# Last output adds of a state-space stage moved into the projection stage, and a layer norm's statistics split at tile 20 instead of 24

## The chip, the cores and the metric

The kernel runs on one Trainium2 chip, on 8 cores. Every core computes the first three layers of the model for all 4096 tokens; from the last attention on, each core works on its own 512 tokens as queries. Nothing is exchanged between cores. The metric is device time in microseconds of the slowest core, from launch to end.

## What is computed

The model has four pre-normalised residual layers. The change lies where the third meets the fourth:

```python
x = x + _L1_attn_ref(_layernorm(x), ...)     # state space
x = x + _L1_ffn_ref(_layernorm(x), ...)      # softmax attention, then experts

# state space
xi, z = jnp.split(x @ W_in, 2, axis=-1)
proj = xi @ W_xp                              # delta, B_raw, C_raw
h = scan of  a_t * h + (B_raw @ W_B) * xi,    a = exp(-exp(A_log) * softplus(delta))
y = (C * h + D * xi) * silu(z)
return y @ W_out

# first steps of the next layer
q, k, v = x @ Wq + bq, x @ Wk + bk, x @ Wv + bv
```

`_layernorm` needs the mean and the variance of every token over its 256 features, after the state-space output has been added to x.

## The kernel before

x stays in SBUF as `g.X`: 32 tiles of 128 tokens by 256 features. The engines' programs are written by hand, one per engine and stage; each runs in its written order, and semaphores join them. A stage ends when all its engines have ended, and then all go on to the next (a branch on each engine, L1603 after the state space, L2041 after the projections).

**State space** (`state_space`). 8 blocks (`NB`) of 512 tokens, 4 tiles (`TPB`) each; `END` is 7, the last. 512 inner features are 4 groups m of 128. For each block and group TensorE (PE) projects the inputs into PSUM `ps_m`, and makes B and C in `ps_p` (`parameters(b, m)`, L1684). VectorE (DVE) multiplies (`state_input`, L1857), scans (L1867), multiplies by C (`state_output`, L1872) and adds the skip (L1880). `parameters(b, m)` waits until DVE has read the previous group's B and C out of `ps_p` (`b_read`, `c_read`). ScalarE (ACT) does the activations and the high part of y (`yT_high`, L1774 and L1835), GpSimd (POOL) the gate (L1964) and the rest of y (`rest_of_outputs`, L1958). PE's `output(b - 1, tiles)` multiplies the y of the block before by W_out into `ps_t`; it waits for that rest. DVE adds it to x and takes `bn_stats` (L1887, L1892) behind groups 2 and 3.

Products are made from three passes, high by high, high by rest, rest by high (L104, L105, L106).

In the last block the output goes into `ps_m`, group by group k, as y comes: `last_output(k)`, 12 matmuls each. The last group's gate and rest are on DVE (L1939, L1942). Behind `last_output(3)` DVE adds the four last tiles and takes their statistics (L1948, L1952), twice one add of two tiles and two `bn_stats`.

The next layer's norm: `layer_stats(g, st, t0, t1)` gives three pieces for the tiles t0 to t1: seven small DVE instructions (`variances`, L172 to L179), a square root on ACT (`roots`, L183) and five on DVE (`inverses`, L189 to L193), with a semaphore wait between any two; `negative_shift` (L200) is one more. `EARLY` is the tile up to which this is done in the state space (24 before): variances behind block 6, roots behind the last gate on ACT, inverses behind group 1 of block 7.

**Projections** (`project_keys_values`). 9 turns i over `SEQ` = blocks 0 to 6, "own", block 7; OWN is 7. ACT normalises the next block but one (`norm`, L2160), takes the turned inputs out of PSUM (L2168), and makes `rest` and the high `parts` of the keys (L2197, L2199). DVE makes the rest of the turned inputs (L2119), of the keys (L2093) and of the weights (L2124), moves the values (L2100), and picks its core's own queries out of x, mean and rstd (`select_own`, L2112, L2114), ending with `norm_own` (L2086). PE turns (L2215), makes keys into `ps_k` and values into `ps_v`. The keys of turn i wait for ACT's `high_ready` of turn i-1.

The last tiles' statistics are finished here: variances behind turn 1, roots behind turn 2, inverses and shift behind turn 3. ACT's `norm(b)` waits on `g.shifted` for the blocks from `EARLY` on; before, that is block 6, normalised in turn 4.

Of the kernel before, what the change touches and what calls it, by code (L numbers as in the profile page):

```python
# [9 lines left out]
ALU = mybir.AluOpType  # L10
# [1537 lines left out]
def state_space(nc, g, a):  # L1548
# [3 lines left out]
    with Scope(nc, "ssm") as st:  # L1552
# [14 lines left out]
        ps_t = st.ps("t", [P, KD, BLK])  # L1567
        ps_m = st.ps("m", [P, NI, BLK])
        ps_p = st.ps("p", [P, 2, BLK])
# [14 lines left out]
        END = NB - 1  # L1584
        EARLY = (NB - 2) * TPB

# [16 lines left out]
        with nc.Block() as block:  # L1603
# [234 lines left out]
            def _(dve):  # L1838
# [70 lines left out]
                for b in range(NB):  # L1909
                    more = b < END  # L1910
                    for m in range(NI):
                        state_input(b, m)
                        scan(b, m)
                        if b == 0 and m == 0:
                            rest_of_inputs(1)
                        if m == 1 and b + 2 < NB:
                            rest_of_inputs(b + 2)
                        if m == 2 and more:
                            rest_of_bc(b + 1)
                        if m == 3 and more:  # L1920
                            step(b + 1)
                        state_output(b, m)
                        skip(b, m)
                        if m >= 2 and 0 < b < END:
                            add(b - 1, m - 2)
                            statistics(b - 1, m - 2)
                        if b == END and m == 1:
                            sum_inverses(dve)
                            negative_shift(dve, g, 0, EARLY)
                        if b == END and m == 2:  # L1930
                            add(END - 1, 0)
                            statistics(END - 1, 0)
                    if b == END - 1:
                        dve.wait_ge(early_done, 1)
                        sum_variances(dve)
# [8 lines left out]
                statistics(END - 1, 1)  # L1944
                for pair in range(TPB // 2):
                    t = END * TPB + 2 * pair
                    dve.wait_ge(o_ready, t + 2)
                    dve.tensor_tensor(g.X[:, t:t + 2, :], g.X[:, t:t + 2, :], ps_m[:, 2 * pair:2 * pair + 2, 0:D],  # L1948
                                      ALU.add).then_inc(x_done, 1)
                    dve.wait_ge(x_done, END * 2 + pair + 1)  # L1950
                    for j in range(2):
                        dve.bn_stats(g.six[:, t + j, :], g.X[:, t + j, :])  # L1952

# [52 lines left out]
def project_keys_values(nc, g, a, k_parts, q_parts):  # L2006
# [10 lines left out]
    with Scope(nc, "pj1") as st:  # L2017
# [7 lines left out]
        ps_k = st.ps("k", [P, KD, BLK])  # L2025
        ps_v = st.ps("v", [P, TPB, BLK])
        w_high, w_rest, x_rest = st.sem("w_high"), st.sem("w_rest"), st.sem("x_rest")
# [10 lines left out]
        v_moved = st.sem("v_moved")  # L2038
        EARLY = (NB - 2) * TPB
        variances, roots, inverses = layer_stats(g, st, EARLY, NT)  # L2040
        with nc.Block() as block:  # L2041
# [36 lines left out]
            def _(dve):  # L2078
# [42 lines left out]
                def rest_of_weight(n):  # L2121
                    halves, whole = weights[n]
                    dve.wait_ge(w_high, n + 1)
                    dve.tensor_tensor(halves.rest[:, :, :], whole[:, :, :], halves.high[:, :, :].bitcast(F32),  # L2124
                                      ALU.subtract).then_inc(w_rest, 1)
                rest_of_weight(0)
                rest_of_inputs(0)
# [3 lines left out]
                for i, b in enumerate(SEQ):  # L2131
# [9 lines left out]
                    if i < OWN - 2:  # L2141
                        for n in range(CHOICES[i], CHOICES[i + 1]):
                            select_own(n)
                    if i == 1:
                        variances(dve)
                    if i == 3:
                        inverses(dve)
                        negative_shift(dve, g, EARLY, NT)

            @block.scalar  # L2150
            def _(act):
# [22 lines left out]
                for i, b in enumerate(SEQ):  # L2174
# [20 lines left out]
                    for m in range(KD):  # L2195
# [4 lines left out]
                                       bias=bias[:, m:m + 1]).then_inc(high_ready, 1)  # L2200
                    if i == 2:
                        roots(act)

            @block.tensor
            def _(pe):
# [12 lines left out]
                for i, b in enumerate(SEQ):  # L2218
# [15 lines left out]
                    if b != "own":  # L2234
                        pe.wait_ge(w_rest, 2)
                        for j in range(TPB):
                            n = b * TPB + j
                            if n >= TPB:
                                pe.wait_ge(v_moved, n - TPB + 1)
                            for k in range(KD):  # L2240
                                last = multiply(pe, ps_v[:, j, 0:D],
                                                xnT[i % 2].at(slice(None), k, slice(j * P, j * P + P)),
                                                wvs.at(slice(None), k), k == 0, k == KD - 1)
                            last.then_inc(v_ready, 1)
# [651 lines left out]
def build(nc, a, out):  # L2896
# [5 lines left out]
    with Scope(nc, "all") as st:  # L2902
# [8 lines left out]
        with Scope(nc, "x") as xs:  # L2911
# [9 lines left out]
            with Scope(nc, "f") as fs:  # L2921
                g.wgT, g.wuT = (Halves(fs, n, [P, KD, IF]) for n in ("wgT", "wuT"))
                g.wdT = Halves(fs, "wdT", [P, FT, D])
                ffn(nc, g, quantized)
                zs.close()
            state_space(nc, g, a)
            ws.close()
# [10 lines left out]
            g.parts_out = [xs.sem(f"parts_out{i}") for i in range(KEEP_PARTS)]  # L2938
            project_keys_values(nc, g, a, k1, q1)
            load_experts(nc, g, a, xs)  # L2940
            softmax_attention(nc, g, k1, q1)
# [53 lines left out]
```

## Time and profile before

| | us |
|---|---|
| median of 3 runs | 1663.0 |
| the three runs | 1663.0, 1701.74, 1656.91 |
| profiled execution, its own time | 1660.11 |
| its span on the slowest core (core 7) | 1658.4 |
| spans of the 8 cores | 1650.2 to 1658.4 |

| engine | busy us | share |
|---|---|---|
| PE | 1566.6 | 94% |
| DVE | 1329.5 | 80% |
| ACT | 969.5 | 58% |
| POOL | 394.8 | 24% |

The profiled execution took 1660.11 us, 1.7 us more than its span. The 1663.0 is the median of runs of their own. Times below, such as 1127.27, are microseconds from the start of the span on core 7. The state space ends and the projections start near 1154; the softmax attention starts near 1227.

### The profile page before, as it was taken

How to read it: one execution, taken by the hardware profiler on the slowest of the kernel's cores; microseconds unless marked ns; L12 is line 12 of the kernel's file. 1: busy time of each engine (PE TensorE's matmuls, PEld its weight loads, DVE VectorE, ACT ScalarE, POOL GpSimd, SP SyncE). 2: the span in 40 equal slices, each digit the busy share in tenths (PEclk: the TensorE clock that was granted, in tenths of full speed). 3: DMA queues.
4: the chain of work that ended last, by engine and by line, in shares of the span. 5: the costliest groups of instructions: out<-in, count | busy, mean ns of one | idle time of the engine just before them, and what ended most of it. 6: DMA issues, size and time to landing. Idle time of an engine off the chain costs nothing. (4 is left out here: it accounts for less than half of the span.)

```text
span 1658.4 us, 42293 instructions; the slowest of 8 cores (1650.2 to 1658.4 us)
## 1 busy us (share of the span) xinstructions
PE 1566.6 (94%) x17798; PEld 1176.2 (71%) x17798; DVE 1329.5 (80%) x2209; ACT 969.5 (58%) x1391; POOL 394.8 (24%) x338
## 2 busy tenths in 40 slices
PE   6999999999999999799999799997978999999987
PEld 4888888888888888689999667775853444444443
DVE  6988888888887777678887567778777999999927
ACT  5444444444444444488776556654733787777871
POOL 1000000000000000299997466545000000000001
PEclk9999999999999999999999999998986999999999
DMA  5000000000000000400000000000353333344000
GB/s 170 2 3 15 15 14 15 15 14 15 15 11 2 2 2 3 110 1 1 1 1 1 23 1 1 1 1 1 126 152 51 56 62 62 62 62 66 2 2 13
DMA packets 34284, 48.58 MB, mean 29 GB/s; under 512 B 7288, under 2 KB 25472, under 8 KB 32640
## 3 DMA queue, kind: packets, MB, share of 16 engines
q1 hardware_dynamic: 34096, 45.86, 12.3%
q8 instruction: 143, 2.34, 0.6%
q14 instruction: 45, 0.37, 0.1%
HBM read 32.28 MB, written 12.32 MB: 27 GB/s over the span
## 5 line engine op out<-in xcount | busy, mean ns | idle before, releaser
L2411 DVE TENSOR_REDUCE soft_pm<-soft_ring 128x1 f32<-128x1024 f32 x256 | 310.5, 1223 | 28.0 <-PE soft_ring L2475 19.8
L2397 ACT ACTIVATE x_X<-soft_ring 128x1024 f32<-128x1024 f32 x256 | 262.1, 1025 | 100.9 <-PE soft_ring L2485 98.1
L632 ACT ACTIVATE tay_qaT<-tay_ring 128x512 f32<-128x512 f32 x128 | 69.5, 595 | 187.3 <-PE tay_ring L731 187.3
L2512 PE MATMUL soft_acc<-x_X,x_V 128*32 128x256 f32 x2048 | 164.7, 394 | 1.7 <-ACT x_X L2397 0.8
L642 ACT ACTIVATE tay_pk<-tay_sc 128x1024 f32<-128x1024 f32 x64 | 65.6, 1025 | 67.5 <-PE tay_ob L113 67.2
L882 POOL TENSOR_TENSOR tay_piece<-tay_piece,tay_inv 128x256 f32<-128x256 f32 (+1 forms) x18 | 11.0, 609 | 358.8 <-DVE tay_inv L878 358.8
L2485 PE MATMUL soft_ring<-soft_q,soft_k 50*128 50x512 f32 x384 | 96.1, 497 | 0.0
L2475 PE MATMUL soft_ring<-soft_k,soft_q 48*128 48x512 f32 x384 | 89.0, 462 | 1.9 <-DVE soft_pm L2411 1.9
L505 DVE SCALAR_TENSOR_TENSOR tay_S<-tay_jn,tay_count,tay_S 128x455 f32<-128x455 f32 (+1 forms) x90 | 51.9, 576 | 48.5 <-PE tay_jn L800 34.2
L2512 PEld LDWEIGHTS soft_acc<-x_X,x_V 128*32 128x32 f32 x2048 | 40.5, 108 | 67.7 <-issue 60.7
L113 PEld LDWEIGHTS tay_jn<-tay_vt,z_quant 128*64 128x64 f32 x1984 | 65.5, 137 | 27.0 <-issue 23.0
L2485 PEld LDWEIGHTS soft_ring<-soft_q,soft_k 50*128 50x128 f32 x384 | 35.7, 183 | 61.3 <-issue 38.7
L113 PE MATMUL tay_jn<-tay_vt,z_quant 128*64 128x65 f32 x1984 | 78.2, 226 | 0.9 <-DVE tay_S L505 0.9
L472 DVE SCALAR_TENSOR_TENSOR tay_pk<-tay_pk,tay_mask 128x1024 f32<-128x1024 f32 x64 | 77.6, 1212 | 0.5 <-ACT tay_pk L642 0.5
L104 PE MATMUL tay_ring<-tay_wo_high,tay_yT_high 128*128 128x256 f32 x256 | 75.8, 296 | 0.1
L1158 POOL TENSOR_TENSOR ffn_v<-ffn_v,ffn_e 128x960 f32<-128x960 f32 (+2 forms) x37 | 73.4, 1985 | 6.7 <-DVE ffn_v L1153 6.7
L113 PE MATMUL tay_ob<-tay_vt,tay_pk 128*64 128x65 f32 x2048 | 73.8, 224 | 0.7 <-issue 0.7
L2374 POOL TENSOR_TENSOR x_U<-x_U,x_be 128x1024 f32<-128x1024 f32 x1 | 2.4, 2382 | 300.0 <-DMA x_g<-in_g 300.0
L105 PE MATMUL tay_ring<-tay_wo_rest,tay_yT_high 128*128 128x256 f32 x256 | 72.4, 283 | 0.0
L106 PE MATMUL tay_ring<-tay_wo_high,tay_yT_rest 128*128 128x256 f32 x256 | 71.9, 281 | 0.0
L113 PEld LDWEIGHTS tay_ob<-tay_vt,tay_pk 128*64 128x64 f32 x2048 | 65.0, 137 | 9.4 <-issue 1.0
L113 PE MATMUL tay_ob<-tay_S,tay_qaT 128*64 128x65 f32 x1984 | 68.6, 221 | 1.0 <-DVE tay_SB L505 0.9
(423 smaller groups left out, 4665.8 us busy)
## 6 DMA issues: line engine op xcount, KB each, us to landing
soft_k<-k SPq DMA_DIRECT2D x72, 128.0 KB, 4.1
k<-x_parts SPq DMA_DIRECT2D x16, 512.0 KB, 3.9
x_X<-in_x SPq DMA_DIRECT2D x3, 1024.0 KB, 14.6
quantized<-tay_piece SPq DMA_DIRECT2D x18, 128.0 KB, 1.7
z_quant<-quantized SPq DMA_DIRECT2D x6, 384.0 KB, 8.7
soft_q<-q SPq DMA_DIRECT2D x72, 32.0 KB, 3.8
x_k<-k SPq DMA_DIRECT2D x18, 128.0 KB, 4.0
x_we<-in_We SPq DMA_DIRECT2D x8, 256.0 KB
```

Source lines behind the costliest of these rows:

```text
L104: pe.matmul(out, a_high, b_high, start=start, stop=False)
L105: pe.matmul(out, a_high, b_rest, start=False, stop=False)
L106: return pe.matmul(out, a_rest, b_high, start=False, stop=stop)
L113: last = pe.matmul(out[c:c + COLUMN_TILE], lhsT[:, c:c + COLUMN_TILE], rhs, start=start, stop=stop, skip_group_check=True)
L472: dve.scalar_tensor_tensor(p, p, 1.0, mask[:, :].unsqueeze(1).to_broadcast([P, HALF, P]), ALU.add, ALU.mult).then_inc(masked, 1)
L632: act.activation(own[:, :, r * PAIR:r * PAIR + PAIR, :], ring[:, BANK["a", n, part], :].rearrange("p (j c t) -> p j c t", j=2, t=P), ACT.S ...
L1158: self.done(pool.tensor_tensor(self.flat(self.w.v), self.flat(self.w.v), self.flat(self.w.e2), ALU.subtract))
L2397: act.activation(pk[:, t % 2, 2 * half:2 * half + 2, :], ring[:, SLOT["sc", t, half], :, :], ACT.Exp).then_inc(exp_done, 1)
L2411: dve.tensor_reduce(pm[h % 2][:, qt, kb:kb + 1], ring[:, SLOT["max", h, qt, kb], :, :], axis=AX.XY, op=ALU.max).then_inc(max_done, 1)
L2475: last = pe.matmul(to[:, r, :], qst[i][rows, qt * P:qt * P + P], kst[i][rows, kb * BLK:kb * BLK + BLK], start=True, stop=True)
L2485: last = pe.matmul(to[:, r, :], kst[h % SLOTS][rows, key:key + P], qst[h % SLOTS][rows, :], start=True, stop=True)
L2512: last = pe.matmul(acc[h % 2][CG * j:CG * j + CG, QUERIES[part]], g.V[:, tile, h, :], pk[:, t % 2, j, QUERIES[part]], start=s == 0 and par ...
```

## The change

- A scope "o" is opened ahead of the state space with one PSUM tile of four banks, `g.last_outputs`. It serves as `ps_m` in the state space and as `ps_v` in the projections, and is closed behind the projections.
- The adds of the last four tiles and their `bn_stats` leave the end of the state space. They are the first thing that DVE does in the projections behind the scaling of a bias. PE's first values wait for them (`last_added`).
- `EARLY` goes from 24 to 20 in both stages. In the state space the variances of tiles 0 to 19 are behind block 5 rather than 6; the inverses and the shift go to the end of DVE's program there. In the projections the variances of tiles 20 to 31 are behind turn 0, roots behind turn 1, inverses and shift behind turn 2. ACT's wait on `g.shifted` therefore begins with block 5, normalised in turn 3.

```diff
-        ps_m = st.ps("m", [P, NI, BLK])
+        ps_m = g.last_outputs
...
-        EARLY = (NB - 2) * TPB
+        EARLY = (NB - 3) * TPB
...
-                        if b == END and m == 1:
-                            sum_inverses(dve)
-                            negative_shift(dve, g, 0, EARLY)
...
-                    if b == END - 1:
+                    if b == END - 2:
                         dve.wait_ge(early_done, 1)
                         sum_variances(dve)
...
                 statistics(END - 1, 1)
-                for pair in range(TPB // 2):
-                    t = END * TPB + 2 * pair
-                    dve.wait_ge(o_ready, t + 2)
-                    dve.tensor_tensor(g.X[:, t:t + 2, :], g.X[:, t:t + 2, :], ps_m[:, 2 * pair:2 * pair + 2, 0:D],
-                                      ALU.add).then_inc(x_done, 1)
-                    dve.wait_ge(x_done, END * 2 + pair + 1)
-                    for j in range(2):
-                        dve.bn_stats(g.six[:, t + j, :], g.X[:, t + j, :])
+                sum_inverses(dve)
+                negative_shift(dve, g, 0, EARLY)
...
-        ps_v = st.ps("v", [P, TPB, BLK])
+        ps_v = g.last_outputs
+        last_added, last_six = st.sem("last_added"), st.sem("last_six")
...
+                def add_last_outputs(pair):
+                    t = NT - TPB + 2 * pair
+                    dve.tensor_tensor(g.X[:, t:t + 2, :], g.X[:, t:t + 2, :], ps_v[:, 2 * pair:2 * pair + 2, 0:D],
+                                      ALU.add).then_inc(last_added, 1)
+                    dve.wait_ge(last_added, pair + 1)
+                    for j in range(2):
+                        dve.bn_stats(g.six[:, t + j, :], g.X[:, t + j, :]).then_inc(last_six, 1)
+                for pair in range(TPB // 2):
+                    add_last_outputs(pair)
                 rest_of_weight(0)
...
-                    if i == 1:
+                    if i == 0:
+                        dve.wait_ge(last_six, TPB)
                         variances(dve)
-                    if i == 3:
+                    if i == 2:
                         inverses(dve)
                         negative_shift(dve, g, EARLY, NT)
...
-                    if i == 2:
+                    if i == 1:
                         roots(act)
...
                             if n >= TPB:
                                 pe.wait_ge(v_moved, n - TPB + 1)
+                            else:
+                                pe.wait_ge(last_added, TPB // 2)
...
+            banks = xs.enter_context(Scope(nc, "o"))
+            g.last_outputs = banks.ps("last", [P, NI, BLK])
             state_space(nc, g, a)
```

DVE's row where block 5 of the state space goes over into block 6, before. `ssm_xi0` is the input of an even block, so the row with it is the first of block 6; the variances of `ssm_ln_a7` are not here but 22 rows on.

```order
1402 L1887 TENSOR_TENSOR x_X<-x_X,ssm_t 128x512
1403 L1892 BN_STATS all_six<-x_X 128x6 x2
1404 L1857 TENSOR_TENSOR ssm_bx<-ssm_p,ssm_xi0 128x512
1405 L1867 SCALAR_TENSOR_TENSOR ssm_hs0<-ssm_ab0,ssm_hs1,ssm_bx 128x512
1406 L1872 TENSOR_TENSOR ssm_bx<-ssm_p,ssm_hs0 128x512
```

The same place in the changed kernel:

```order
1402 L1887 TENSOR_TENSOR x_X<-x_X,ssm_t 128x512
1403 L1892 BN_STATS all_six<-x_X 128x6 x2
1404 L172 TENSOR_TENSOR ssm_ln_a7<-all_six 128x20
1405 L173 TENSOR_SCALAR all_mean<-ssm_ln_a7 128x20
1409 L177 TENSOR_TENSOR ssm_ln_a7<-ssm_ln_a7,all_six 128x20
1410 L179 TENSOR_SCALAR ssm_ln_v7<-ssm_ln_a7 128x20
1411 L1857 TENSOR_TENSOR ssm_bx<-ssm_p,ssm_xi0 128x512
1413 L1872 TENSOR_TENSOR ssm_bx<-ssm_p,ssm_hs0 128x512
```

Seven small rows now stand ahead of block 6, and none ahead of block 7. DVE's row at the end of the state space and the start of the projections, before (from the last group's gate on):

```order
1457 L1939 TENSOR_TENSOR ssm_y<-ssm_y,ssm_sz1 128x512
1459 L1942 TENSOR_TENSOR ssm_yT_rest<-ssm_y,ssm_yT_high 128x512
1460 L1892 BN_STATS all_six<-x_X 128x6 x2
1461 L1948 TENSOR_TENSOR x_X<-x_X,ssm_m 128x512
1462 L1952 BN_STATS all_six<-x_X 128x6 x2
1463 L1948 TENSOR_TENSOR x_X<-x_X,ssm_m 128x512
1464 L1952 BN_STATS all_six<-x_X 128x6 x2
1465 L1603 UNCONDITIONAL_BRANCH
1467 L2080 TENSOR_SCALAR x_bq1<-x_bq1 128x2
1468 L2124 TENSOR_TENSOR pj1_wk_rest<-x_wk1,pj1_wk_high 128x512
```

And in the changed kernel:

```order
1451 L1936 TENSOR_TENSOR ssm_y<-ssm_y,ssm_sz1 128x512
1453 L1939 TENSOR_TENSOR ssm_yT_rest<-ssm_y,ssm_yT_high 128x512
1454 L1892 BN_STATS all_six<-x_X 128x6 x2
1455 L189 RECIPROCAL all_rstd<-ssm_ln_a7 128x20
1460 L200 SCALAR_TENSOR_TENSOR x_shift<-all_mean,all_rstd 128x20
1461 L1603 UNCONDITIONAL_BRANCH
1463 L2072 TENSOR_SCALAR x_bq1<-x_bq1 128x2
1464 L2121 TENSOR_TENSOR x_X<-x_X,o_last 128x512
1465 L2125 BN_STATS all_six<-x_X 128x6 x2
1466 L2121 TENSOR_TENSOR x_X<-x_X,o_last 128x512
1467 L2125 BN_STATS all_six<-x_X 128x6 x2
1468 L2116 TENSOR_TENSOR pj1_wk_rest<-x_wk1,pj1_wk_high 128x512
```

The adds went from ahead of the branch to behind it; the inverses and the shift, which had stood between groups 1 and 2 of block 7, are ahead of it. In turns 2 and 3 of the projections DVE's row before had the inverses behind the one pick of turn 3 (L2114 three rows, then L189 to L200); in the changed kernel they stand behind the two picks of turn 2:

```order
1497 L2106 SCALAR_TENSOR_TENSOR x_Xq<-x_X,x_hot,x_Xq 128x1024
1499 L2106 SCALAR_TENSOR_TENSOR x_rstd_q<-all_rstd,x_hot,x_rstd_q 128x4
1500 L189 RECIPROCAL all_rstd<-pj1_ln_a8 128x12
1505 L200 SCALAR_TENSOR_TENSOR x_shift<-all_mean,all_rstd 128x12
1506 L2111 TENSOR_TENSOR pj1_xnT0_rest<-pj1_t,pj1_xnT0_high 128x1024
```

## Rows read from the trace of the kernel before

**Rows 1.** Windows, core 7: length, busy PE, PEld, DVE, ACT, POOL, then clock.
```profile
1100.00:1127.00 27.00, 27.00 (x148) 20.71 (x144) 22.10 (x32) 17.59 (x26) 12.30 (x11) 1.00 0.00 1
```
**Rows 2.** Timeline, block 5 into 6: start, length, engine, line, tiles, idle before.
```profile
1098.28 0.75 DVE L1892 BATCH_NORM_STATS2 all_six<-x_X 128x6 f32<-128x256 f32 x2
1100.32 0.69 DVE L1857 TENSOR_TENSOR ssm_bx<-ssm_p,ssm_xi 128x512 f32<-128x512 f32 x1 [1.28 <-PE ssm_p L1684]
1102.46 0.69 DVE L1872 TENSOR_TENSOR ssm_bx<-ssm_p,ssm_hs 128x512 f32<-128x512 f32 x1
...
1104.59 0.50 PE L1684 MATMUL ssm_p<-ssm_bc_high,w_w_params_high 64*128 64x512 f32 x2
```
**Rows 3.** Timeline, block 6 into 7, DVE and PE.
```profile
1123.08 1.04 DVE L172 TENSOR_TENSOR ssm_ln_a<-all_six 128x24 f32<-128x24 f32 x1
1126.40 0.68 DVE L1857 TENSOR_TENSOR ssm_bx<-ssm_p,ssm_xi 128x512 f32<-128x512 f32 x1
...
1123.32 0.51 PE L1684 MATMUL ssm_p<-ssm_bc_high,w_w_params_high 64*128 64x512 f32 x2
1130.03 0.50 PE L1684 MATMUL ssm_p<-ssm_bc_high,w_w_params_high 64*128 64x512 f32 x2 [2.76 <-DVE ssm_bx L1872]
1132.42 0.28 PE L104 MATMUL ssm_t<-w_w_out_high,ssm_yT_high 128*128 128x256 f32 x1
```
**Rows 4.** Timeline, POOL: rests of y in blocks 6 (first row, of block 5's y) and 7.
```profile
1102.79 2.98 POOL L1958 TENSOR_TENSOR ssm_yT_rest<-ssm_y,ssm_yT_high 128x512 fp32r<-128x512 f32 x2 [1.49 <-ACT ssm_yT_high L1774]
1126.81 3.41 POOL L1958 TENSOR_TENSOR ssm_yT_rest<-ssm_y,ssm_yT_high 128x512 fp32r<-128x512 f32 x2 [1.50 <-ACT ssm_yT_high L1774]
1142.90 3.87 POOL L1958 TENSOR_TENSOR ssm_yT_rest<-ssm_y,ssm_yT_high 128x512 fp32r<-128x512 f32 x2
```
**Rows 5.** Timeline, DVE in block 7: inverses, next group, last gate, last statistics of block 6.
```profile
1134.79 0.30 DVE L189 RECIPROCAL all_rstd<-ssm_ln_a 128x24 f32<-128x24 f32 x1
1136.98 0.68 DVE L1857 TENSOR_TENSOR ssm_bx<-ssm_p,ssm_xi 128x512 f32<-128x512 f32 x1
1145.66 1.65 DVE L1939 TENSOR_TENSOR ssm_y<-ssm_y,ssm_sz 128x512 f32<-128x512 f32 x1
1148.62 0.75 DVE L1892 BATCH_NORM_STATS2 all_six<-x_X 128x6 f32<-128x256 f32 x2
```
**Rows 6.** Timeline, PE: last outputs, at half and at full clock.
```profile
1145.51 0.41 PE L105 MATMUL ssm_m<-w_w_out_rest,ssm_yT_high 128*128 128x256 f32 x1
1151.28 0.27 PE L106 MATMUL ssm_m<-w_w_out_high,ssm_yT_rest 128*128 128x256 f32 x1
```
**Rows 7.** Timeline, DVE: end of the state space, head of the projections.
```profile
1150.89 0.69 DVE L1948 TENSOR_TENSOR x_X<-x_X,ssm_m 128x512 f32<-128x512 f32 x1 [1.52 <-PE ssm_m L106]
1152.98 0.75 DVE L1952 BATCH_NORM_STATS2 all_six<-x_X 128x6 f32<-128x256 f32 x2
...
1156.65 0.69 DVE L2124 TENSOR_TENSOR pj_wk_rest<-x_wk,pj_wk_high 128x512 fp32r<-128x512 f32 x1 [2.44 <-ACT pj_wk_high L2170]
1157.89 1.23 DVE L2119 TENSOR_TENSOR pj_xnT_rest<-pj_t,pj_xnT_high 128x1024 fp32r<-128x1024 f32 x1 [0.55 <-ACT pj_xnT_high L2168]
```
**Rows 8.** Timeline, turns 2 to 6 of the projections: DVE, ACT, PE.
```profile
1187.51 1.22 DVE L2119 TENSOR_TENSOR pj_xnT_rest<-pj_t,pj_xnT_high 128x1024 fp32r<-128x1024 f32 x1
1192.63 0.20 DVE L189 RECIPROCAL all_rstd<-pj_ln_a 128x8 f32<-128x8 f32 x1
...
1184.61 2.07 ACT L2160 ACTIVATE pj_xn<-x_X,x_shift,all_rstd 128x256 f32<-128x256 f32 x4
1193.93 2.08 ACT L2160 ACTIVATE pj_xn<-x_X,x_shift,all_rstd 128x256 f32<-128x256 f32 x4 [2.73 <-DVE x_shift L200]
1197.63 0.68 ACT L2199 ACTIVATE x_parts<-pj_k,x_bk 128x512 fp32r<-128x512 f32 x1
...
1189.84 0.47 PE L104 MATMUL pj_k<-pj_xnT_high,pj_wk_high 128*128 128x512 f32 x1
1206.60 0.67 PE L2215 MATMUL pj_t<-all_ident,x_U 128*128 128x128 f32 x4 [2.31 <-DVE x_U L2086]
```

More of the change, by code:

```diff
@@ L2038, in project_keys_values @@
         v_moved = st.sem("v_moved")
-        EARLY = (NB - 2) * TPB
+        EARLY = (NB - 3) * TPB
         variances, roots, inverses = layer_stats(g, st, EARLY, NT)
@@ L2939, in build @@
             project_keys_values(nc, g, a, k1, q1)
+            banks.close()
             load_experts(nc, g, a, xs)
```

## Prediction, written before the changed kernel ran

> **What bounds the kernel now.** I read the page first: PE 94% busy, DVE 80%, and a chain that ended last with nothing of this change in it, since it covers only the tail. So I went to the stretch that the change touches, from block 5 of the state space to the softmax attention, by windows and then by the timeline of each engine.
>
> In the blocks of the state space PE is the bound: from 1100 to 1127 it was busy 27.00 of 27.00 us, DVE only 22.10 [rows 1]. DVE there waits for PE, 1.28 us ahead of block 6 [rows 2]. That turns over where block 7 begins. DVE spends 3.32 us on the early variances, from 1123.08 to the next L1857 at 1126.40, although PE had begun that group's B and C at 1123.32. PE's next one, at 1130.03, waits 2.76 us for DVE's read (L1872) [rows 3]. From here to the end of the stage one chain runs through all engines: B and C, scan, y, its high part (ACT), its rest (POOL), outputs (PE). PE ends at 1151.28 + 0.27 = 1151.55 [rows 6]. Then DVE alone finishes the second add and its statistics, to 1152.98 + 0.75 = 1153.73, and the projections begin 0.3 us later [rows 7].
>
> In the projections three engines share the bound. Two stalls matter. ACT waits 2.73 us for the shift before it normalises block 6, at 1193.93. And PE waits 2.31 us for DVE's own queries, until 1206.60 [rows 8]; the chain to them runs over DVE, so what delays DVE up to there is paid in full.
>
> **The change, part by part.**
>
> *Variances a block sooner.* Behind block 5 DVE's statistics end at 1098.28 + 0.75 = 1099.03. The seven small instructions add 3.36 us (3.32 and a hop of 0.04; 20 tiles wide rather than 24, which for instructions this short I count as the same), so block 6 begins at 1102.39, not 1100.32: 2.07 us late. The read that PE waits for ended at 1102.46 + 0.69 = 1103.15 and would end at 1105.22. PE took its turn at 1104.59; it saw DVE's read 0.15 us late in block 7 (1129.88 to 1130.03), so it would now start at 1105.37: **PE loses 0.8** [rows 2]. No more slack follows up to 1127, since PE is busy throughout [rows 1].
>
> *Variances no longer ahead of block 7.* PE's B and C of group 0 start at 1123.32 + 0.8, take 1.0 us, and DVE starts at 1125.1. By block 6 (1100.32 to 1103.15) it needs 2.83 us to the end of the read, and 0.15 to PE: 1128.1 against 1130.03, **1.9 earlier** (2.76 - 0.8), hardly any wait left [rows 2, 3]. PE's outputs of block 6 came 2.39 us behind that, at 1132.42; by that they could start at 1130.5, but they need POOL's rest. It started at 1126.81, now 0.8 later, and takes 2.98 or 3.41 us (both rows are of the same two instructions), so it ends at 1130.6 to 1131.0 [rows 4]. I take 2.98, since in block 7 DVE's timing against POOL becomes that of block 6: outputs at 1130.7, **1.7 earlier**.
>
> *Inverses out of block 7.* They cost DVE 1136.98 - 1134.79 = 2.19 us between groups 1 and 2 [rows 5]. DVE's next group then waits for PE instead, which is 1.7 early, so DVE comes out about 2.3 early. But the last gate (L1939) took 1.65 us where such instructions take 0.7, and ended at 1147.31, 0.54 after POOL's pair of 3.87 us, at 1146.77 [rows 4, 5]. That pair hangs on ACT and so on PE's outputs, 1.7 early. So the last y is 1.7 early, not 2.3, and with it PE's last outputs: PE ends at 1151.55 - 1.7 = 1149.85.
>
> The Trainium skill, "SBUF — State Buffer", section "Who interferes with whom", says that a VectorE instruction with both inputs in SBUF is fully blocked by a GpSimd one that reads SBUF; this gate has both inputs there, and the 1.65 us agree. Without that rule the gate would be 0.6 us sooner.
>
> *The end of the stage.* DVE's last statistics end at 1149.37 - 1.7 = 1147.67 [rows 5]; behind them come the inverses and the shift. Their price is 2.19 us with POOL at work beside them, and 1193.93 - 1192.63 = 1.30 in the projections without [rows 5, 8]; POOL has nothing left here, so 1.3: DVE ends at 1149.0, before PE. The stage ends with PE, at 1149.85, rather than with DVE at 1153.73: **3.9 earlier** (1.7, and 2.2 for the adds). With 2.19 DVE would end at 1149.86, which is the same.
>
> *The adds at the head of the projections.* They cost DVE 1153.73 - 1150.89 = 2.84 us. The cover: in times of before, DVE was free at 1156.65 - 2.44 = 1154.21; adds until 1157.1, the weight's rest (0.69) until 1157.8, and the inputs' rest waited for ACT until 1157.89 [rows 7]. **Zero**, with 0.1 us to spare; if ACT were earlier or the adds slower, each microsecond counts once, at most 2.84. Behind the adds in DVE's queue stand just those two, and PE waits for the second. PE's wait for `last_added` comes far later, and its first turns write other banks. The matmuls of the values go into banks that DVE has emptied by then.
>
> *Variances behind turn 0, inverses behind turn 2.* The variances add 1.3 us one turn sooner; DVE's next rows then wait less for ACT's keys, and by turn 2 DVE waits for ACT as before. The inverses now start where L2119 stood, at 1187.51, and ACT may normalise block 5 at 1187.5 + 1.3 = 1188.8. It used to start at 1184.61: **a new stall of 4.2**. Its keys of turn 3 follow 2.0 later and take 2.4: done at 1193.2. PE's keys of turn 4 wait for them: 1193.4 instead of 1189.84, 3.5 late. They take 3.0, ACT's last part of turn 4 begins 1.4 behind them, at 1197.8, where it was 1197.63 [rows 8]. The old stall of 2.73 at block 6 is gone, since its shift is done. So the new stall takes the old one's place, a turn sooner and longer, and the end is **0.2 later**. PE's own programme is then 1.4 late (its turn 4 ended so), which the 2.31 us ahead of the own queries cover. From 1206.60 on all is as before, 0.2 late.
>
> *Shared banks, two semaphores.* The matmuls and reads are the same in number and shape; zero.
>
> **Sum.** 1.7 + 2.2 - 0 - 0.2 = 3.7 us. The profiled execution took 1660.11 us, so **1656.4 us**. That execution lies 2.9 us below the median of 1663.0; the runs of before spread from 1656.91 to 1663.0, one at 1701.74 aside, so 3 us either way is the scatter of one run.
>
> **The rivals.**
>
> *The clock gives more.* In the last outputs PE ran at half clock (0.41 us a matmul, 1.2 GHz) and then at full (0.28, 2.4 GHz) [rows 6]. PE had idled 2.76 us, and twice about 1 us, before. With the long idle gone it may stay at full clock; then `last_output(3)` waits for DVE's rest, PE ends near 1148.7, and DVE, at 1149.0, ends the stage: 0.8 to 1.0 more, 1655.4. Against it: the short waits for POOL stay, and they came just before the half clock.
>
> *The sooner variances only move the hole.* If PE loses in block 6 what it gains in block 7 (a POOL instruction that blocks DVE longer there, or a longer wait of PE), the 1.7 is gone and 2.2 - 0.2 = 2.0 are left: 1658.1. For it: PE has only 1.44 us of slack there. Against: 2.07 us against 1.44 leaves 0.8 at most by the rows.
>
> *The adds are not hidden.* The cover is 0.1 us. If they come back in full, 3.7 - 2.8 = 0.9: 1659.2. This is also the case in which moving the adds doesn't do what it is there to do.
>
> *Slower than before.* The wait for the shift at block 5 leaves PE nearly idle from the end of turn 3's values to 1193.4, some 3 us. If PE then ran at half clock, 12 matmuls of keys and 24 of values would take 2.4 and 2.3 us more (a value matmul of 256 columns every 0.21 us instead of 0.12), and ACT and DVE wait for both: 0.2 + 4.7 lost against 3.9 won, 1661.1. It decides once more than 3.9 us reach the own queries. For it: after idle stretches of this length such rows are seen at half clock (after 1151.55, too). Against: half clock seldom lasted through so many matmuls. The Trainium skill, "TensorE: Matmul & The Clock Gate", section "HAM oscillation — how this bites in real kernels", says that a long idle gap of PE throttles it again; here that speaks against the change.
>
> **How the numbers follow.** Forecast 0.50, more from the clock 0.20, hole moved 0.12, adds not hidden 0.10, slower 0.08. Their times run from 1655.4 to 1661.1; with 3 us of scatter either way, 1652 to 1664 holds about 0.85. A difference under 2%, 33 us, can't be told from no change here, and no case comes near it: 0.98 within 2%, 0.01 on either side.
>
> **What would show it.** In the profile of the changed kernel: L1857 of block 6 about 2 us behind PE's B and C, and PE's next L1684 waiting about 0.8 us for DVE; no 2.76 us wait in block 7; PE's last matmul of the state space, not DVE, ahead of the branch, and ACT's first row of the projections 0.3 us behind it; L2121 and L2125 between the bias and the weight's rest, and the inputs' rest still waiting for ACT; ACT waiting about 4 us for the shift before turn 3's keys, PE some 2 to 3 us for ACT behind it, nothing at block 6. The state space should be 3.9 us shorter from block 5 to its end, the projections 0.2 longer. Wrong would be a wait of PE in block 6 near 3 us, a row of PE at half clock behind 1193, or a difference that comes from outside this stretch.

## The result, and the profile after

The changed kernel takes 1657.26 us (median of 20 runs, 1650.49 to 1809.01); the kernel before, run between them, 1663.07 (20 runs, 1656.91 to 1801.29). The ratio is 0.9967, 95% interval 0.9954 to 0.998: 5.5 us won (3.3 to 7.6 of 1663), far inside 2%, as forecast. The prediction was 1656.4 us, 3.7 us won. The ratio is taken without the runs in which a die was held to a lower clock (4 of the 20 changed ones, from 1714.66 on); the other 16 fall into two groups, nine from 1650.49 to 1653.38 and seven from 1656.67 to 1661.26, and in each of the seven one pair of cores shows a mean clock of 0.964 to 0.968.

The profiled execution took 1659.72 us, hardly less than the 1660.11 of before. Its slowest cores are the reason, for it is one of the seven: cores 0 and 1 were granted a lower clock from the second turn of the projections on, 0.81 from 1175 to 1198 and again from 1280 to 1320, where core 5 had 1.00. So I read core 7, the core of the rows of before.

Cores: span and mean granted clock of TensorE.
```profile
core 0: 1658.0 us, clock 0.966
core 1: 1656.5 us, clock 0.966
...
core 7: 1647.9 us, clock 0.979
```

Block 5 into 6, where [rows 2] stood, core 7: start, length, engine, line, tiles, idle before.
```profile
1093.65 0.75 DVE L1892 BATCH_NORM_STATS2 all_six<-x_X 128x6 f32<-128x256 f32 x2
1097.72 0.69 DVE L1857 TENSOR_TENSOR ssm_bx<-ssm_p,ssm_xi 128x512 f32<-128x512 f32 x1
1098.54 2.00 DVE L1867 TENSOR_TENSOR_SCAN ssm_hs<-ssm_ab,ssm_hs,ssm_bx 128x512 f32<-128x512 f32 x1
1100.57 0.69 DVE L1872 TENSOR_TENSOR ssm_bx<-ssm_p,ssm_hs 128x512 f32<-128x512 f32 x1
...
1101.41 0.50 PE L1684 MATMUL ssm_p<-ssm_bc_high,w_w_params_high 64*128 64x512 f32 x2 [1.37 <-DVE ssm_bx L1872]
...
1098.16 3.43 POOL L1949 TENSOR_TENSOR ssm_yT_rest<-ssm_y,ssm_yT_high 128x512 fp32r<-128x512 f32 x2 [1.50 <-ACT ssm_yT_high L1774]
```

PE now waits 1.37 us, not 0.8: DVE's scan ran beside POOL's rest of y and took 2.00 us, where it took 1.28 before.

Block 6 into 7 and the last gate, where [rows 3 to 5] stood.
```profile
1121.15 0.69 DVE L1857 TENSOR_TENSOR ssm_bx<-ssm_p,ssm_xi 128x512 f32<-128x512 f32 x1 [1.28 <-PE ssm_p L1684]
1139.69 1.67 DVE L1936 TENSOR_TENSOR ssm_y<-ssm_y,ssm_sz 128x512 f32<-128x512 f32 x1
...
1124.13 0.51 PE L1684 MATMUL ssm_p<-ssm_bc_high,w_w_params_high 64*128 64x512 f32 x2
...
1123.62 2.99 POOL L1949 TENSOR_TENSOR ssm_yT_rest<-ssm_y,ssm_yT_high 128x512 fp32r<-128x512 f32 x2 [1.49 <-ACT ssm_yT_high L1774]
1136.91 3.90 POOL L1949 TENSOR_TENSOR ssm_yT_rest<-ssm_y,ssm_yT_high 128x512 fp32r<-128x512 f32 x2
```

The 2.76 us wait of [rows 3] is gone, DVE waits for PE again, and POOL's pair takes 2.99 us rather than 3.41. The last gate still ends only behind POOL's next pair.

End of the state space and head of the projections, where [rows 6, 7] stood.
```profile
1143.33 0.26 DVE L189 RECIPROCAL all_rstd<-ssm_ln_a 128x20 f32<-128x20 f32 x1
1144.47 0.18 DVE L200 SCALAR_TENSOR_TENSOR x_shift<-all_mean,all_rstd 128x20 f32<-128x20 f32 x1
1144.97 0.17 DVE L2072 TENSOR_SCALAR x_bq<-x_bq 128x2 f32<-128x2 f32 x1 [0.32 <-PEq L1603]
1145.04 0.68 DVE L2121 TENSOR_TENSOR x_X<-x_X,o_last 128x512 f32<-128x512 f32 x1
...
1147.14 0.75 DVE L2125 BATCH_NORM_STATS2 all_six<-x_X 128x6 f32<-128x256 f32 x2
1147.81 0.67 DVE L2116 TENSOR_TENSOR pj_wk_rest<-x_wk,pj_wk_high 128x512 fp32r<-128x512 f32 x1
1148.61 1.23 DVE L2111 TENSOR_TENSOR pj_xnT_rest<-pj_t,pj_xnT_high 128x1024 fp32r<-128x1024 f32 x1
...
1147.55 1.02 ACT L2171 ACTIVATE pj_xnT_high<-pj_t 128x1024 fp32r<-128x1024 f32 x1
...
1144.22 0.28 PE L106 MATMUL o_last<-w_w_out_high,ssm_yT_rest 128*128 128x256 f32 x1
1149.89 0.80 PE L104 MATMUL pj_k<-pj_xnT_high,pj_wk_high 128*128 128x512 f32 x1 [2.37 <-DVE pj_xnT_rest L2111]
```

DVE ends with the shift (1144.47 + 0.18 = 1144.65), 0.15 us behind PE (1144.50), so by that hair DVE and not PE ends the stage. The adds stand between the bias and the weight's rest, which ends at 1148.48; ACT's part for the next row ends at 1148.57. So the adds cost nothing, with 0.1 us to spare, as forecast.

Turns 2 to 6, where [rows 8] stood; the last row is the same place on core 5.
```profile
1177.73 0.22 DVE L189 RECIPROCAL all_rstd<-pj_ln_a 128x12 f32<-128x12 f32 x1
...
1179.07 2.08 ACT L2163 ACTIVATE pj_xn<-x_X,x_shift,all_rstd 128x256 f32<-128x256 f32 x4 [4.13 <-DVE x_shift L200]
...
1183.58 0.77 PE L104 MATMUL pj_k<-pj_xnT_high,pj_wk_high 128*128 128x512 f32 x1 [1.94 <-ACT x_parts L2202]
1184.14 0.63 PE L105 MATMUL pj_k<-pj_xnT_rest,pj_wk_high 128*128 128x512 f32 x1
1197.89 1.31 PE L2218 MATMUL pj_t<-all_ident,x_U 128*128 128x128 f32 x8 [0.40 <-DVE x_U L2078]
...
1186.06 0.40 PE L105 MATMUL pj_k<-pj_xnT_rest,pj_wk_high 128*128 128x512 f32 x1
```

ACT's stall is 4.13 us (4.2 forecast). Behind it PE ran 7 matmuls of the keys at half clock (0.63) on core 7, none on core 5 (0.40), behind the same wait of 1.95.

Windows, core 7: state space from block 6's first B and C, projections to the own queries, from there to the attention. Columns as in [rows 1]; first before, then after.
```profile
1099.31:1151.55 52.24, 46.92 (x271) 37.94 (x270) 43.72 (x62) 24.02 (x36) 25.45 (x18) 0.93 0.00 1
1151.55:1206.60 55.05, 43.45 (x273) 38.29 (x273) 39.67 (x86) 36.63 (x63) 7.48 (x2) 0.94 0.29 105
1206.60:1227.29 20.69, 17.99 (x101) 15.35 (x101) 12.52 (x25) 11.57 (x19) 0.19 (x1) 0.92 0.48 172
```
```profile
1094.68:1144.48 49.80, 45.19 (x271) 35.54 (x270) 41.84 (x61) 24.01 (x36) 26.08 (x18) 1.00 0.00 1
1144.48:1197.89 53.41, 44.88 (x273) 39.07 (x273) 40.42 (x87) 36.84 (x63) 7.47 (x2) 0.94 0.30 108
1197.89:1217.05 19.16, 16.46 (x101) 14.14 (x101) 12.52 (x25) 11.56 (x19) 0.19 (x1) 1.00 0.52 186
```

In the first and third stretch PE is busy 1.7 and 1.5 us less for the same matmuls, and its granted clock is 1.00 rather than 0.93 and 0.92. That gain wasn't in my sum; for the first stretch it was a rival.

The same over all cores. Each number is the time in us from the start of block 6's first B and C, median of 8 cores. "B,C 6/1" is the start of PE's row L1684 for group 1 of block 6; "PE's last output" is the end of its last matmul of the state space; the others are starts of PE's rows in the projections (first transposes, first keys, transposes of the own queries) and of the attention's first scores. "adds", "stats" and the others are the experiments below.

| | B,C 6/1 | B,C 7/1 | PE's last output | first turned | first keys | own queries | attention |
|---|---|---|---|---|---|---|---|
| before | 5.28 | 30.72 | 52.29 | 55.50 | 59.93 | 107.15 | 127.81 |
| after | 6.73 | 29.45 | 49.79 | 51.01 | 55.21 | 103.82 | 123.34 |
| adds | 5.28 | 30.72 | 52.30 | 53.35 | 57.55 | 104.75 | 125.42 |
| stats | 6.73 | 29.45 | 49.79 | 53.75 | 58.19 | 106.52 | 125.67 |
| var late | 5.28 | 30.72 | 52.35 | 53.56 | 57.76 | 106.07 | 125.20 |
| cover | 6.73 | 29.47 | 49.82 | 51.03 | 56.31 | 105.22 | 124.35 |
| var in 6 | 5.29 | 28.01 | 48.35 | 49.57 | 53.76 | 102.46 | 121.59 |
| shift first | 6.73 | 29.44 | 49.79 | 51.00 | 55.19 | 101.33 | 120.47 |
| both | 5.28 | 28.00 | 48.35 | 49.56 | 53.77 | 99.28 | 118.41 |
| 24 tiles | 5.28 | 30.72 | 52.36 | 53.61 | 57.81 | 103.43 | 122.57 |
| short rest | 6.02 | 28.74 | 49.07 | 50.28 | 54.48 | 102.84 | 122.75 |
| both, filler | 5.28 | 28.00 | 48.35 | 49.56 | 53.77 | 97.90 | 117.03 |

Of the 5.5 us, 4.5 lie in this stretch by the medians (127.81 - 123.34). By the slowest of 8 cores, which sets the metric, it is 3.3 in this profile (128.90 before, 125.62 on core 0 with its lower clock) and 5.0 in the second profile of the changed kernel (123.92; its median is 123.18). From the attention's start to a core's end the median core takes 430.8 us in both profiles of this table and 429.2 in that second one, so no gain behind the stretch is seen clear of scatter; the last microsecond of the 5.5 is inside the interval.

### The profile page after: what moved, and what is told of

Same layout as the page of the kernel before. It is cut to its first block and busy times, and to the rows that moved or that the text cites. A ratio compares the mean times of both kernels' runs of the same rounds, so it can differ in the third digit from the quotient of the medians.

```text
span 1658.0 us, 42295 instructions; the slowest of 8 cores (1644.3 to 1658.0 us)
## 1 busy us (share of the span) xinstructions
PE 1572.5 (95%) x17798; PEld 1177.7 (71%) x17798; DVE 1329.7 (80%) x2209; ACT 970.1 (59%) x1391; POOL 395.6 (24%) x338
## 5 line engine op out<-in xcount | busy, mean ns | idle before, releaser
L2517 PE MATMUL soft_acc<-x_X,x_V 128*32 128x256 f32 x2048 | 168.8, 403 | 1.7 <-ACT x_X L2402 0.8
```

What stands on the lines that cost most here:

```text
L2517: last = pe.matmul(acc[h % 2][CG * j:CG * j + CG, QUERIES[part]], g.V[:, tile, h, :], pk[:, t % 2, j, QUERIES[part]], start=s == 0 and par ...
```

## The experiments

The kernel before took 1656.7 to 1658.2 us beside the runs below (1661.28 beside the last), not 1663.07. So a run's time is to be set beside that, and beside the changed kernel's 1651.1 from such a session, not beside 1657.26.

**The two halves.** The adds moved, all statistics as before (`EARLY` 24, variances and inverses at their old places):

```diff
-        EARLY = (NB - 3) * TPB
+        EARLY = (NB - 2) * TPB
-                    if b == END - 2:
+                    if b == END - 1:
```

> The shared banks and the moved adds alone; all statistics where they were (24 tiles, variances behind block 6, inverses behind group 1 of block 7, and in the projections turns 1, 2 and 3). Both theories: PE's 2.76 us wait in block 7 is there, PE's wait for the shift moves back to turn 4. Theory A (the adds are worth the time from PE's last matmul to DVE's last statistics, and are covered in the projections): from PE's last matmul of the state space to its first turn of the projections 1.2 us instead of 3.2, PE's last matmul unmoved, the turn for the own queries 2.0 earlier counted from block 6, the attention 2.0 earlier: about 1661 against 1663 of before. Theory B (the adds come back at the head): first turn 2.0 earlier, first keys not earlier, total unchanged. By A more than half of the measured gain of 4.5 us (median core, to the attention's start) is not here.

The reverse: the kernel before with the statistics' part alone, the adds still at the end of the state space.

> The statistics alone: 20 tiles, variances behind block 5, inverses at the end of the state space ahead of the last adds, turns 0, 1 and 2 in the projections; the adds and their statistics stay in the state space. Theory A: PE starts B and C of group 1 of block 6 1.4 us later than before and of block 7 1.3 us earlier; with the 2.76 us wait gone no core falls to half clock in the last outputs, so PE's last matmul comes 1.4 us earlier on a core that was at full clock before and 2.5 on the median core; still 3.2 us to the first turn. In the projections the wait for the shift is 4.1 us at block 5 and the own queries come 0.2 to 1 earlier than before counted from the first turn. Attention 2 to 3 us earlier than before. Theory B (the sooner variances only move the hole): PE's last matmul unmoved, all of the gain is in the adds.

Measured: adds 1653.31 us against 1657.28 (0.998, 0.997 to 0.999), statistics 1655.47 (0.997, 0.993 to 1.0009). To the attention they win 2.39 and 2.14 us, together 4.53, against 4.47 for both: the parts simply add. The statistics' interval reaches past 1, so their share rests on the traces. In the adds' run the attention is nearer because PE's first turned inputs follow its last output by 1.05 us, not 3.21; in the head DVE shows the same cover:

```profile
1153.65 0.68 DVE L2117 TENSOR_TENSOR pj_wk_rest<-x_wk,pj_wk_high 128x512 fp32r<-128x512 f32 x1
1154.47 1.23 DVE L2112 TENSOR_TENSOR pj_xnT_rest<-pj_t,pj_xnT_high 128x1024 fp32r<-128x1024 f32 x1
```

In the statistics' run (core 7) the inverses stand ahead of the last adds and push them back. Before, the first add began 0.66 us ahead of PE's end (1150.89 against 1151.55); here PE ends at 1144.95 and the add begins at 1145.04, so 0.75 later against PE, and PE's next start waits 3.96 us rather than the 3.2 that I expected here:

```profile
1144.94 0.18 DVE L200 SCALAR_TENSOR_TENSOR x_shift<-all_mean,all_rstd 128x20 f32<-128x20 f32 x1
1145.04 0.68 DVE L1947 TENSOR_TENSOR x_X<-x_X,ssm_m 128x512 f32<-128x512 f32 x1
...
1148.90 2.07 PE L2214 MATMUL pj_t<-all_ident,pj_xn 128*128 128x128 f32 x8 [3.96 <-ACT pj_xn L2159]
```

**Only the variances back behind block 6**, still over 20 tiles.

```diff
-                    if b == END - 2:
+                    if b == END - 1:
```

> The changed kernel with one part undone: the variances of its 20 tiles stand behind block 6 again. Theory A: block 6 loses nothing (B and C of its group 1 at 5.28 us from group 0, not 6.73), PE waits about 2.8 us in block 7 again (30.7 us from there, not 29.45), and with that long wait half clock can come back in some cores' last outputs: PE's last matmul 1.3 us later than in the changed kernel at full clock, up to 2.5 with half clock. Theory B (hole only moved): PE's last matmul not later than in the changed kernel.

One run, 1652.34 us. The wait of block 7 is back (core 3):

```profile
1126.21 0.50 PE L1684 MATMUL ssm_p<-ssm_bc_high,w_w_params_high 64*128 64x512 f32 x2 [2.77 <-DVE ssm_bx L1872]
```

PE's last output is at 52.35, as before, where it is 49.79 with the variances a block sooner. On the two cores whose clock stayed full it is 50.84. So the place of the variances is worth 1.05 us (50.84 against 49.79; 1.3 was expected), and the half clock behind the wait 1.5 more on five cores and 2.8 on one.

**Is the cover really 0.1 us?** Four more `bn_stats` at the head, into a tile that nobody reads:

```diff
+                        dve.bn_stats(spare[:, 2 * pair + j, :], g.X[:, t + j, :])
```

> The changed kernel with four more bn_stats (0.35 us each, 1.4 in all, into a buffer that nobody reads) among the adds at the head of the projections. Theory A (cover of 0.1 us): the inputs' rest starts 1.3 us later behind the first turn and PE's first keys with it: 5.5 us from PE's first turn instead of 4.2; attention 1.3 later. Theory B (the adds lie in idle time with room): first keys unmoved.

The four took 4 x 0.33 = 1.3 us (start to start) and the first keys came 1.10 later (1.3 was expected), the attention 1.01. One run, 1651.62 us: a difference of 1 us isn't seen in single times, only in the traces. DVE's row shows no wait left:

```profile
1150.24 0.68 DVE L2117 TENSOR_TENSOR pj_wk_rest<-x_wk,pj_wk_high 128x512 fp32r<-128x512 f32 x1
1150.84 1.22 DVE L2112 TENSOR_TENSOR pj_xnT_rest<-pj_t,pj_xnT_high 128x1024 fp32r<-128x1024 f32 x1
```

**The two stalls the change makes.** First, the variances inside block 6, behind group 1, where DVE has slack and no one waits:

```diff
+                        if b == END - 1 and m == 1:
+                            dve.wait_ge(early_done, 1)
+                            sum_variances(dve)
```

> The changed kernel with the variances of its 20 tiles inside block 6, behind DVE's group 1, where DVE waits 2.6 us for PE in the kernel before. Theory A (the 1.45 us that PE loses at the start of block 6 are DVE's lateness against a slack of 1.4, so work of 1.5 to 2.8 us costs nothing where DVE waits 2.6): B and C of group 1 of block 6 at 5.28 us from group 0, of group 1 of block 7 at 28.0, PE's last matmul 48.35 instead of 49.8, attention 1.4 earlier, about 121.9. Theory B (the variances cost the same wherever they stand in a block): a wait of PE behind group 2 or 3 of block 6, and PE's last matmul at 49.8.

Second, the inverses and the shift ahead of turn 2's two picks rather than behind them:

```diff
+                    if i == 2:
+                        inverses(dve)
+                        negative_shift(dve, g, EARLY, NT)
                     if i < OWN - 2:
```

> The changed kernel with the inverses and the shift of turn 2 ahead of DVE's two picks rather than behind them (3.1 us sooner). Theory A (ACT's wait for the shift sets DVE and PE up to the own queries): ACT's wait falls from 4.1 to about 1.1 us, PE's wait for ACT's parts in turn 4 (1.94 us) and its half clock there are gone, own queries 2.8 to 3 us earlier, attention at 120.4 us instead of 123.3. Theory B (the stall is covered by what waits for the own queries anyway, as my prediction had it for PE): own queries unmoved.

> Both of the last two edits in the changed kernel. Theory A: they add up, since one is before the state space's end and one behind it: 1.4 + 2.9 = 4.3 us, attention at 119.0, the kernel about 4 us or 0.25% faster than the changed one, 0.6% faster than before. Theory B: at most 0.1% faster than the changed kernel.

One run each, 1651.21 and 1647.45 us (a second run of each took 1808.02 and 1780.6); together, median of six, 1647.72 (ratio to the kernel before 0.9946, 0.9932 to 0.9959). With the variances inside, B and C of 6/1 are at 5.29 and PE's last output at 48.35, 1.44 sooner than in the changed kernel: the whole loss of block 6. With the shift first ACT's stall falls to:

```profile
1177.28 2.08 ACT L2163 ACTIVATE pj_xn<-x_X,x_shift,all_rstd 128x256 f32<-128x256 f32 x4 [1.08 <-DVE x_shift L200]
```

No keys of turn 4 ran at half clock on any core, and the attention is 2.9 us sooner (2.7 against the changed kernel's second profile). Both together give 4.93, against 1.75 and 2.87 alone, which is 4.62; I take the other 0.3 for scatter in the clock, which no run here separates.

**24 tiles instead of 20**, all else as changed, the variances behind block 6.

> The changed kernel with 24 tiles in the early statistics instead of 20, so that their variances have to stand behind block 6; the projections' statistics (8 tiles) stay in turns 0, 1 and 2. State space as in the run with late variances: 2.76 us wait in block 7, PE's last matmul at 52.3 (50.9 on cores at full clock). Projections: the shift is there two turns before block 6 is normalised, so ACT waits for nothing; own queries 2.8 us earlier counted from the first keys than in the changed kernel (45.8 instead of 48.6). Attention at 122.3, that is 1 us earlier than in the changed kernel. If the wait for the shift were not what holds the projections up, the attention would be at 125.2, as with late variances.

One run, 1648.78 us, the attention at 122.57. From turn 1's keys to the own queries it takes 34.3 us, as with the shift first (34.3), where before took 36.3 (core 7 of each). So ending the statistics a turn sooner is what wins there; taking block 5 out of the early set gave it back. The rest hangs on the clock behind the wait in block 7, which this kernel keeps.

**Is it the idle that halves the clock?** In the adds' run PE waits 2.27 us for the own queries. Here it multiplies the identity twice in that wait:

```diff
+                    if i == OWN:
+                        keep_busy(pe, g, ps_t[:, 0, :], 2)
```

> The adds alone moved (all statistics as before), so PE again waits 2.27 us for its own queries and runs 7 matmuls behind it at half clock (0.63 us rather than 0.39). Here PE multiplies the identity twice (512 columns each, into the bank of the turned inputs, which the own queries then overwrite) inside that wait. If the idle time is what halves the clock, the idle before the own queries falls to about 0.6 us, no matmul of the keys behind it is at half clock, and from the own queries to the first scores of the attention it takes 19.1 us instead of 20.66. If it is something else in the turn (the matmuls' mix, or DVE's work), it stays at 20.7.

```profile
1197.63 1.88 PE L121 MATMUL pj_t<-all_ident 128*128 128x512 f32 x4
1199.97 1.41 PE L2221 MATMUL pj_t<-all_ident,x_U 128*128 128x128 f32 x8 [0.46 <-DVE x_U L2079]
1201.13 0.48 PE L104 MATMUL pj_k<-pj_xnT_high,pj_wk_high 128*128 128x512 f32 x1
1201.45 0.39 PE L105 MATMUL pj_k<-pj_xnT_rest,pj_wk_high 128*128 128x512 f32 x1
```

In the adds' run, without filler:

```profile
1199.62 1.52 PE L2219 MATMUL pj_t<-all_ident,x_U 128*128 128x128 f32 x8 [2.27 <-DVE x_U L2079]
1201.36 0.63 PE L105 MATMUL pj_k<-pj_xnT_rest,pj_wk_high 128*128 128x512 f32 x1
```

With filler all 12 keys run at full clock on all 8 cores, against 7 to 9 at half on 7 of 8 without. From the own queries to the end of PE's work in the stage it takes 17.97 us instead of 19.44.

**The same at the head**, with both alterations above:

```diff
                 turn(0)
+                keep_busy(pe, g, ps_k[:, 0, :], 2)
```

> Variances inside block 6 and the shift ahead of the picks, as in the run with both, and two multiplications of the identity between the first turned inputs and the first keys, where PE idled 2.37 us and then ran 9 matmuls of the keys at half clock. If the idle causes the half clock, those 9 fall from 0.43 to 0.23 us apart: the first keys end 1.8 us sooner, ACT's keys and PE's wait of 1.73 for them move with it, and the attention starts 1.0 to 1.8 us sooner than without it (116.7 to 117.4 us behind block 6's first B and C). If the idle is too little changed, because the wait of 1.2 us ahead of the turned inputs already costs the clock, or DVE or ACT is the bound of the first turn, it stays at 118.4. Against the kernel before: 0.6 to 0.7% faster.

> The changed kernel itself, unaltered, beside the version with filler on the same chip: 1657 us by its earlier median if the kernel before stays at 1663, ratio 0.9967; attention 122.4 to 123.3 us behind block 6's first B and C. It tells how much of the others' ratio is theirs: the one with both alterations and filler should be 0.3 to 0.4% below it.

```profile
1146.75 1.88 PE L121 MATMUL pj_k<-all_ident 128*128 128x512 f32 x4
1149.29 0.50 PE L104 MATMUL pj_k<-pj_xnT_high,pj_wk_high 128*128 128x512 f32 x1 [0.66 <-DVE pj_xnT_rest L2111]
1149.63 0.40 PE L105 MATMUL pj_k<-pj_xnT_rest,pj_wk_high 128*128 128x512 f32 x1
```

1644.8 us (ratio 0.9922, 0.9906 to 0.9938), beside the changed kernel's 1651.1 (0.9966, 0.9956 to 0.9976) and 1658.21 of before on the same chip. The keys of turn 0 have 0 to 2 slow matmuls instead of 6 to 10, and the attention starts 1.4 us sooner (118.41 to 117.03). That gain of the filler rests on the traces, since the intervals of the two ratios, 0.9932 to 0.9959 without it and 0.9906 to 0.9938 with it, overlap. With all three alterations the kernel beats both others, by 13 and 6 us of 1658.

**Is it POOL that stretches the scan?** The changed kernel, where POOL makes the rest of y of block 5's groups 2 and 3 for 8 of 512 columns only (the rest of that computation is left out):

```diff
+                    c = slice(0, 8) if b == END - 2 and m >= 2 else slice(None)
-                    pool.tensor_tensor(yT.rest[:, m, :], y[:, m, :], yT.high[:, m, :].bitcast(F32), ALU.subtract
+                    pool.tensor_tensor(yT.rest[:, m, c], y[:, m, c], yT.high[:, m, c].bitcast(F32), ALU.subtract
```

> The changed kernel, in which POOL makes the rest of y for the last two groups of block 5 only for 8 of 512 columns: that part of the computation is left out, so that POOL hardly works beside DVE's first scan of block 6. The variances stay behind block 5. If it is POOL's two instructions (3.43 us together) that made that scan take 2.00 us rather than 1.28, the scan takes 1.28 here, PE waits 0.7 us instead of 1.37 for group 1's B and C (6.0 us behind group 0's instead of 6.73), as the prediction had it, and all up to the attention is 0.7 us sooner. If the scan was long for another reason (its place behind the variances), it stays at 2.00 and 6.73. The wait of PE for the rest of y ahead of the outputs of block 5 may shrink too, which I do not count.

```profile
1096.63 1.28 DVE L1867 TENSOR_TENSOR_SCAN ssm_hs<-ssm_ab,ssm_hs,ssm_bx 128x512 f32<-128x512 f32 x1
...
1096.78 1.13 POOL L1950 TENSOR_TENSOR ssm_yT_rest<-ssm_y,ssm_yT_high 128x8 fp32r<-128x8 f32 x1 [0.31 <-ACT ssm_yT_high L1774]
...
1098.79 0.51 PE L1684 MATMUL ssm_p<-ssm_bc_high,w_w_params_high 64*128 64x512 f32 x2 [0.66 <-DVE ssm_bx L1872]
```

The scan takes 1.28 us, PE waits 0.66, and B and C are 0.74 late (6.02 against 5.28): the 0.8 of the prediction. The block works both ways: POOL's 8 columns, 0.20 us when alone, took 1.13, until the scan ended at 1097.91.

## Why the prediction was right, and where it wasn't

It was right in what gets shorter and in which order, and too small in sum: 3.7 us against 4.5 in the stretch. Several of its sizes were wrong, and they partly cancelled. That 1656.4 lies 0.9 us from the measured median is luck: I took 3.7 from the profiled 1660.11, while from the median of 1663.0 it would have been 1659.3, and 1657.26 lies in no group of runs that stand close together. By its own steps:

- **"PE loses 0.8"** in block 6: mis-sized. It lost 1.45. I moved the scan by 2 us and kept its 1.28, though POOL's pair at 1102.79 stood in [rows 4], and the moved scan would run from about 1103.2. The short rest shows 0.74 without POOL. The Trainium skill, "SBUF — State Buffer", section "Who interferes with whom", says that a VectorE instruction with two SBUF inputs contends with a GpSimd one that reads SBUF. I used it for the gate only; it holds for the scan too.
- **"1.9 earlier"** behind the variances in block 7: 1.27, by that same 0.65; the other side of the step, no wait left, was right.
- **PE's end "1.7 earlier"**: 2.50. At equal clock it is 1.39 (51.18 on core 5 of before, all of whose last outputs ran at full clock, against 49.79): 1.05 for the variances' place by the run with them late, and the 0.34 left I put down to the inverses', which no run moves alone. The rest, 1.1, is the rival "the clock gives more", which came true beside the forecast: with the 2.76 us wait gone, no last output runs at half clock on any core, while before 0.93 was granted over the stretch. I held the short waits for POOL against it; they are still there (1.26 and 1.66 us) and the clock stays full behind them.
- **2.2 for the adds off the end, zero at the head**: right but for 0.2. From the last output to the first turned inputs it was 3.21 and is 1.22, that is 2.0; the 0.15 by which DVE's shift outlasts PE is missing (1.05 in the adds' run, without it). The cover is 0.1 as worked out; the added load came through at 1.1 of 1.3.
- **"0.2 later"** for the new stall: right at equal clock, short of the clock's part. From turn 1's keys to the own queries it takes 36.28 us before and 36.31 after on core 5, whose keys of turn 4 stayed at full clock, but 37.30 on core 7, where 7 of them ran at half. That was the rival "slower", with the half clock that the prediction named as a sign of being wrong, at a fifth of its price (1.0 of 4.7).
- **"From 1206.60 on all is as before"**: wrong. The 1.4 us that PE came late, and I said was covered by the 2.31 us idle, took that idle away (0.40 left, 0.96 on core 5), and with it the half clock of the keys behind: 20.66 to 19.1 us, 1.5 won. The filler in that wait wins the same 1.5.

So 3.7 = 1.7 + 2.2 - 0.2 became, over the medians, 2.5 + 2.0 + 0.2 (PE's first transposes took 2.03 us behind an idle of 3.21 and take 1.82 behind 1.20) - 1.4 + 1.1, which is 4.47 before rounding. Of the 1.4 about 1.0 is the half clock of turn 4 and some 0.4 that of turn 0, whose keys had 6 to 12 slow matmuls where before they had 7 to 11. The last term is 1.5 less what cores 0 and 1 lost in that profile. What I called cover, idle of PE, was itself a cost.

Whether "the sooner variances only move the hole" is answered: half of it. Of the 2.7 us won in block 7, 1.45 were lost in block 6, and the variances behind group 1 of block 6 keep it all.

## What to carry to other kernels

When work moves in time, look at what the other engines do at its new place, and price each moved instruction by a row that had that neighbour. The waits of PE of 1.95 to 2.8 us in this stretch cost their length and, on many cores, up to a dozen matmuls at half clock behind them. Remove such a wait, or fill it with matmuls into a free bank, even where another engine seems to bound the stage. And look for the slot inside a block where DVE has slack, rather than the seam between blocks, where all engines wait for its first read.

## What the runs showed of the hardware

The clock's answer to the same idle isn't always the same. Behind waits of 2.27 us in the adds' run 7 of 8 cores ran 7 to 9 matmuls at half clock and one ran none; behind 1.95 us (with 0.73 shortly before) in the profile above 5 of 8 cores ran 6 to 8, three none, two of them those with the lower clock. Behind a wait of 1.56 us at the own queries no core did, in any of the four runs that had it. The Trainium skill, "TensorE: Matmul & The Clock Gate", section "HAM oscillation — how this bites in real kernels", says that a kernel which lets PE idle long between bursts starts each burst throttled; the filler's runs agree, at 1.5 and 1.4 us for one wait each.

Half clock at the head lasts differently long: in the profile above 6 to 12 slow matmuls of turn 0 put turn 1's keys 10.7 to 12.3 us behind the first keys, and up to there the cores hardly differ by anything else. Part of the scatter between cores comes from there.

The scan takes 1.28 us or, beside POOL's work, 1.42 to 2.00. It isn't always the scan that gets longer: beside the 8 columns it stayed at 1.28, and POOL's instruction took 1.13 us instead of 0.20.
